# The two large spline convolutions of a graph network: who stores the gathered slots, who issues the window loads, and how many row buffers the last one has

### What does this kernel compute?

```python
def spline_conv(x, row, col, basis, idx, W, b):
    # out[i] = 1/|N(i)| * sum_{j in N(i)} sum_s b_s(u_ij) * x[j] @ W[k_s] + b
    z = jnp.einsum('ni,kio->nko', x, W).reshape(N * K, Fout)      # K = 125
    gathered = z[col[:, None] * K + idx]
    msg = jnp.einsum('es,eso->eo', basis, gathered)
    out = jax.ops.segment_sum(msg, row, num_segments=N)
    return out / jnp.maximum(deg, 1.0)[:, None] + b
...
h = elu(spline_conv(ones, row, col, basis, idx, stn1_w, stn1_b))
h = elu(spline_conv(h, row, col, basis, idx, stn2_w, stn2_b))        # the second
h = elu(h @ stn3_w + stn3_b)
t = h @ stn4_w + stn4_b
new_pseudo = jnp.clip(pseudo + t[col] - t[row], 0.0, 1.0)
basis2, idx2 = spline_basis(new_pseudo)
return spline_conv(x, row, col, basis2, idx2, conv_w, conv_b)        # the third
```

### What does the change do?

GpSimd only gathers; before it fills a slot again it waits until the slot's last store is done. SyncE waits for each slot's gathers, issues its store, waits until it has landed, and counts it in `done`. The window loads move from SyncE into ScalarE's stream: of the eight sums of a half-block four are taken, then the 16 loads (and the row of steps) of a later half-block are issued, then the other four sums are taken. In the second convolution the loads are for the half-block two ahead, as there are two buffers; the third has four buffers of rows, steps, basis and spread, and loads four half-blocks ahead, and the sides of the next block are made behind the loads.

```diff
+    bufs = 2 if moved is None else 4
...
-        rin = sb(f"{name}_rin", [P, 2, GW2, words])
+        rin = sb(f"{name}_rin", [P, bufs, GW2, words])
...
-        basis = sb(f"{name}_basis_sb", [P, 2, GW2, 25, 5])
-        spread = sb(f"{name}_spread_sb", [P, 2, GW2, feats, WN])
+        basis = sb(f"{name}_basis_sb", [P, bufs, GW2, 25, 5])
+        spread = sb(f"{name}_spread_sb", [P, bufs, GW2, feats, WN])
...
                 for u in range(RING):
+                    if not first:
+                        pool.wait_ge(stored[u], t * 16)
+                        pool.sem_inc(pool_turn, 1)
+                    if u == RING - 1 and not last:
+                        take_places(t + 1, 1 - h)
                     gather_slot(h, u)
-                    if u == 2 and not last:
-                        take_places(t + 1, 1 - h)
-                    if not (first and u == 0):
-                        store_slot(t if u else t - 1, (u - 1) % RING)
-                    if not (first and u < 2):
-                        slot_done(t if u >= 2 else t - 1, (u - 2) % RING)
...
+            with sp.Fori(0, turns) as t:
+                for u in range(RING):
+                    sp.wait_ge(gathered[u], t * (16 * slot) + 16 * slot)
+                    sp.sem_inc(sp_turn, 1)
+                    sp.dma_start(rows_v[:, bass.ds(t * tiles + u * slot, slot), :], ring[:, u, :, :]).then_inc(stored[u], 16)
+                    sp.wait_ge(stored[u], t * 16 + 16)
+                    sp.sem_inc(done, 1)
...
+                def load_half(b, v, q):
+                    r = (v * 2 + q) % bufs
+                    if q == 0:
+                        landed = act.value_load(need[0:1, bass.ds(b, 1)], min_val=1, max_val=slots)
+                        act.wait_ge(done, landed)
+                        act.sem_inc(act_turn, 1)
+
+                    act.wait_ge(spread_made, (o * NB + b) * (2 * pieces) + (q + 1) * pieces)
+                    act.sem_inc(act_turn, 1)
+                    for half_q in range(2):
...
+                        for w in range(G):
+                            act.dma_start(rin[:, r, half_q * G + w, :],
+                                          d.rows[bass.ds(offs[w], P), first_word:first_word + words])\
+                                .then_inc(loaded[r], 16)
...
                 def blocks_of(i, last=False):
...
+                    if moved is not None:
+                        for v in range(2):
+                            for q in range(2):
+                                take_sums(i * 2 + v, v, q, 0)
+                                if not last:
+                                    load_half(i * 2 + v + 2, v, q)
+                                if not (last and v):
+                                    make_sides(i * 2 + v + 1, q)
+                                take_sums(i * 2 + v, v, q, 1)
+                        take_blocks(i)
+                        return
+                    def take_half(v, q):
+                        take_sums(i * 2 + v, v, q, 0)
+                        if not (last and v):
+                            load_half(i * 2 + v + 1, 1 - v, q)
+                        take_sums(i * 2 + v, v, q, 1)
```

More of the change, by code:

```diff
@@ L869, in flow_conv @@
     pool_turn = sem(f"{name}_pool_turn")
-    sp_turn = sem(f"{name}_sp_turn")
-    loaded = [sem(f"{name}_loaded{q}") for q in range(2)]
+    sp_turn, act_turn = sem(f"{name}_sp_turn"), sem(f"{name}_act_turn")
+    loaded = [sem(f"{name}_loaded{r}") for r in range(2 if moved is None else 4)]
     seq = sem(f"{name}_seq")
@@ L928, in flow_conv @@
         if moved is not None:
-            trow = sb(f"{name}_trow", [P, 2, GW2 * WN, 4])
+            trow = sb(f"{name}_trow", [P, bufs, GW2 * WN, 4])
             tsel = sb(f"{name}_tsel", [P, GW2, WN, 3])
@@ L943, in _ @@
         def _(pool):
-            rows_v = d.rows[0:EP, first_word:HID].rearrange("(t p) w -> p t w", p=P)
             def take_places(t, h):
@@ L954, in gather_slot @@
                         in_offset=bass.IndirectOffsetOnAxis(ap=at[:, h, u, j:j + 1], axis=0)).then_inc(gathered[u], 16)
[L956 to L963, removed]
             def turn_of_slots(t, h, first=False, last=False):
@@ L984, in _ @@
             turn_of_slots(turns - 1, (turns - 1) % 2, last=True)
-            store_slot(turns - 1, RING - 1)
-            slot_done(turns - 1, RING - 2)
-            slot_done(turns - 1, RING - 1)
         @block.sync
@@ L998, in _ @@
             sp.dma_start(wsb[:, :, :], weight).then_inc(weight_loaded, 16)
[L1000 to L1031, removed]
+            rows_v = d.rows[0:EP, first_word:HID].rearrange("(t p) w -> p t w", p=P)
@@ L1038, in _ @@
             dve.sem_inc(added, 1)
-            dve.sem_inc(spread_made, 2 * pieces)
+            dve.sem_inc(spread_made, bufs * pieces)
             if moved is None:
@@ L1064, in deepen, with body @@
                     .then_inc(b_deep, 1)
-            def body(b, item, q):
+            def body(b, item, pair_item, v, q):
                 m = item * 2 + q
+                r = (v * 2 + q) % bufs
+                used = pair_item if bufs == 4 else item
                 def after_step(n):
@@ L1074, in make_spread @@
                         w = slice(k * 2, k * 2 + 2)
-                        dve.tensor_tensor(spread[:, q, w, :, :], bc(mark[:, q, w, :].unsqueeze(2), [P, 2, feats, WN]),
-                                          bc(rin[:, q, w, 0:feats].unsqueeze(3), [P, 2, feats, WN]), ALU.mult)\
+                        dve.tensor_tensor(spread[:, r, w, :, :], bc(mark[:, q, w, :].unsqueeze(2), [P, 2, feats, WN]),
+                                          bc(rin[:, r, w, 0:feats].unsqueeze(3), [P, 2, feats, WN]), ALU.mult)\
                             .then_inc(spread_made, 1)
-                        dve.wait_ge(spread_made, (m + 2) * pieces + k + 1)
+                        dve.wait_ge(spread_made, (m + bufs) * pieces + k + 1)
                 def make_mark():
@@ L1090, in make_basis @@
                     for w in (slice(0, G), slice(G, GW2)):
-                        dve.tensor_tensor(basis[:, q, w, :, :],
+                        dve.tensor_tensor(basis[:, r, w, :, :],
                                           bc(plane[:, q, w, :, :].rearrange("p g a b -> p g (a b)").unsqueeze(3),
@@ L1097, in make_basis @@
                             dve.wait_ge(basis_made, m * 2 + 1)
-                dve.wait_ge(loaded[q], (item + 1) * loads)
+                dve.wait_ge(loaded[r], (used + 1) * loads)
                 dve.wait_ge(summed, m * pieces + pieces)
-                dve.tensor_scalar(rel[:, :], rin[:, q, :, src_word], c.first[:, bass.ds(b, 1)], None, ALU.subtract)\
+                dve.tensor_scalar(rel[:, :], rin[:, r, :, src_word], c.first[:, bass.ds(b, 1)], None, ALU.subtract)\
                     .then_inc(seq, 1)
                 if moved is None:
-                    h = rin[:, q, :, src_word + 4:src_word + 19].rearrange("p w (k j) -> p w k j", j=5)
+                    h = rin[:, r, :, src_word + 4:src_word + 19].rearrange("p w (k j) -> p w k j", j=5)
                     make_plane(h)
@@ L1113, in body @@
                     return
-                dve.tensor_tensor(pos[:, q, :, :], rin[:, q, :, src_word + 1:src_word + 4], rin[:, q, :, feats:feats + 3],
+                dve.tensor_tensor(pos[:, q, :, :], rin[:, r, :, src_word + 1:src_word + 4], rin[:, r, :, feats:feats + 3],
                                   ALU.add).then_inc(seq, 1)
@@ L1120, in body @@
                                   bc(mark[:, q, :, :].rearrange("p g r -> p (g r)").unsqueeze(2), [P, GW2 * WN, 3]),
-                                  trow[:, q, :, 0:3], ALU.mult).then_inc(seq, 1)
+                                  trow[:, r, :, 0:3], ALU.mult).then_inc(seq, 1)
                 make_spread(0)
@@ L1154, in blocks_of @@
                                 earlier(scale, i, item, 1)
-                            body(i * 2 + v, o * NB + i * 2 + v, q)
+                            body(i * 2 + v, o * NB + i * 2 + v, item, v, q)
                     earlier(deepen, i, item, 2)
@@ L1170, in _ @@
         def _(pe):
-            pe.sem_inc(summed, 2 * pieces)
+            pe.sem_inc(summed, bufs * pieces)
             pe.wait_ge(weight_loaded, 16)
@@ L1201, in _, with body @@
                 pe.sem_inc(b_moved, 1)
-            def body(b, item, q):
+            def body(b, item, v, q):
                 m = item * 2 + q
+                r = (v * 2 + q) % bufs
                 for w in range(GW2):
@@ L1209, in body @@
                     if w % 4 == 0:
-                        pe.wait_ge(spread_made, (m + 2) * pieces + w // 2 + 2)
+                        pe.wait_ge(spread_made, (m + bufs) * pieces + w // 2 + 2)
                         pe.wait_ge(taken, item * (2 * pieces) + pp + 2)
                     last = pe.matmul(acc[pp % BANKS][:, (w % 2) * WN * feats:(w % 2 + 1) * WN * feats],
-                                     basis[:, q, w, :, :].rearrange("p a b -> p (a b)"),
```

(58 more changed lines are left out.)

### Where does the old version spend its time?

The page is one execution under the profiler, slowest core; times in us unless marked ns, Lnnn a source line. Parts: engine busy times, 40 slices in busy tenths (PEclk is TensorE's granted clock), DMA queues, the critical chain, the costliest instruction groups (busy, mean ns, idle before and its releaser), DMA issues. The chain is left out here.

```text
span 11353.9 us, 178091 instructions
## 1 busy us (share of the span) xinstructions
PE 5981.1 (53%) x38968; PEld 5122.2 (45%) x38968; DVE 7706.5 (68%) x17239; ACT 2997.7 (26%) x8407; POOL 7562.0 (67%) x7456
## 2 busy tenths in 40 slices
PE   3366666663765799999899455555555200000000
PEld 2355565553665577767777344444444100000000
DVE  9966666663776576667667466666665188888888
ACT  0022222221222344444444233333333001111111
POOL 5077777773000888888886688888885377777773
PEclk9977877776887899999999777777777555555555
DMA  1120000008222444444444333334333122222221
GB/s 45 34 77 3 3 3 3 3 3 9 30 31 38 95 94 95 94 94 95 93 94 89 50 61 61 61 60 62 60 60 56 25 57 57 57 57 57 57 63 44
DMA packets 1788555, 605.06 MB, mean 53 GB/s; under 512 B 1595943, under 2 KB 1729575, under 8 KB 1788260
## 3 DMA queue, kind: packets, MB, share of 16 engines
q1 hardware_dynamic: 1078132, 311.05, 14.5%
q0 software_dynamic: 255648, 274.30, 12.4%
q10 hardware_dynamic: 454736, 19.28, 3.3%
HBM read 430.75 MB, written 172.95 MB: 53 GB/s over the span
## 5 line engine op out<-in xcount | busy, mean ns | idle before, releaser
L1213 PE MATMUL c_acc<-c_spread_sb,c_basis_sb 128*125 128x256 f32 (+1 forms) x12544 | 2569.2, 375 | 1436.7 <-DVE c_basis_sb L1091 1101.0
L1213 PEld LDWEIGHTS c_acc<-c_spread_sb,c_basis_sb 128*125 128x125 f32 x12544 | 2274.8, 232 | 1702.5 <-issue 1482.2
L1605 POOL DMA_INDIRECT at_ring<-gat_table,at_place x1568 | 1655.0, 1055 | 701.6 <-issue 701.3
L1312 ACT ACTIVATE c_sums<-c_acc 125x512 f32<-125x512 f32 (+1 forms) x3136 | 1538.3, 491 | 1935.7 <-PE c_acc L1213 1888.8
L952 POOL DMA_INDIRECT c_ring<-hid_table,c_at x1568 | 1681.9, 1073 | 478.6 <-issue 439.7
L608 POOL DMA_INDIRECT rec<-rk_rec,rk_place x1568 | 1642.2, 1047 | 517.6 <-issue 469.3
L952 POOL DMA_INDIRECT c_ring<-feat_table,c_at x1568 | 1629.3, 1039 | 477.9 <-issue 460.6
L1075 DVE TENSOR_TENSOR c_spread_sb<-c_mark,c_rin 128x512 f32<-128x512 f32 (+1 forms) x3136 | 1747.3, 557 | 60.3
L1862 PE MATMUL gr_hps<-ident,gr_hs 128*32 128x128 f32 x98 | 29.8, 408 | 2148.4 <-DVE gr_xs L1696 2148.4
L1101 DVE TENSOR_SCALAR c_rel<-c_rin,first 128x16 f32<-128x16 f32 x392 | 104.0, 265 | 1332.5 <-DMA c_rin<-rows 603.2
L1862 PEld LDWEIGHTS gr_hps<-ident,gr_hs 128*32 128x32 f32 x98 | 6.3, 108 | 2162.7 <-DVE gr_xs L1696 2162.7
(11 more groups left out here) (356 smaller groups left out, 10079.7 us busy)
## 6 DMA issues: line engine op xcount, KB each, us to landing
c_rin<-rows SPq DMA_DIRECT2D x3136, 42.0 KB
c_rin<-rows SPq DMA_DIRECT2D x3136, 20.0 KB
rows<-c_ring POOLq DMA_DIRECT2D x392, 128.0 KB
rows<-rk_blank SPq DMA_DIRECT2D x112, 252.0 KB
rows<-c_ring POOLq DMA_DIRECT2D x392, 72.0 KB
rows<-at_ring SPq DMA_DIRECT2D x196, 144.0 KB
rec<-rk_rec,rk_place POOLq DMA_INDIRECT x1568
c_ring<-hid_table,c_at POOLq DMA_INDIRECT x1568
```

Source lines behind the costliest of these rows:

```text
L1213: last = pe.matmul(acc[pp % BANKS][:, (w % 2) * WN * feats:(w % 2 + 1) * WN * feats], basis[:, q, w, :, :].rearrange("p a b -> p (a b)"), ...
L1312: act.activation(sums[:, :, at:at + 2 * WN].rearrange("p f (k n) -> p k f n", n=WN), acc[pp % BANKS][:, 0:pair].rearrange("p (k f n) -> p ...
L1605: pool.indirect_dma_start(out=ring[:, u, j, :], out_offset=None, in_=d.gat_table, in_offset=bass.IndirectOffsetOnAxis(ap=place[:, u, j:j + ...
```

### What were the times without the change?

| what | value |
|---|---|
| time, median of three | 11371.41 us (11357.6 to 11372.22) |
| profiled execution: its time, its span | 11356.33 us, 11353.9 us |
| busy over the span: PE, DVE, ACT, POOL | 53%, 68%, 26%, 67% |
| gathers of the second convolution, first to last start | 3682.0 to 6198.7 us |
| gathers of the third, first to last start | 6282.3 to 8720.4 us |

### What was predicted before the run?

ScalarE's in-order stream was to bound both convolutions: issues, work and mix wait make 77 us a pair for 51.4 and 69 for 50, +1,250 and +930 us over 49 pairs, taken as 2,130; forecast 13,500 us, range 12,800 to 14,200.

### What happened to the run time?

The kernel now needs 24.5% more time.

The kernel after takes 14148.44 us (median of 8 runs, 14134.14 to 14149.87) against 11362.48 us (8 runs) of the kernel before on the same chips: ratio 1.2449, 95% interval 1.2436 to 1.2463, some 2,790 us slower. The two convolutions hold all of it. From the first gather of the second to the first gather of the third it was 2,600 us before and is 4,232 us (3685.4 to 7917.5 us); from there to the last TensorE product of the third it was 2,492 us and is 3,656 us.

A forecast was written before the change was run, and what follows sets the result against it.

The forecast's parts named there:

- GpSimd set the pace before: Both convolutions before the change: GpSimd's gathers and stores bound a pair, 51.4 us in the second, 50 us in the third.
- the gathers would speed up: GpSimd in the second convolution: without 8 stores a pair, it could do a pair in about 43 us instead of 51.4.
- issues, sums and the wait for the mix add up: ScalarE's stream in both convolutions: 77 us a pair for 51.4 in the second, 69 for 50 in the third.
- a surcharge for slower issues on ScalarE: ScalarE's load issues: 0.38 us each against SyncE's 0.33 us, adding some 3 us a pair.
- the step itself: The whole change over both convolutions: +1,250 us and +930 us over 49 pairs, taken as 2,130 us in all.
- The other side: ScalarE's issues mostly run beside activations and inside waits; GpSimd's shorter turn sets the pace, near 10,700 us; faster 0.05.
- four buffers do not shorten an in-order stream: Third convolution: its four buffers give ScalarE's stream no relief, so the pair stays at 69 us.

### Why was the prediction right, and what was mis-sized in it?

The cause of the measured slowdown is that ScalarE works through its stream in order: the 64 window loads of a pair of blocks, at 0.56 us each, were put between the sums that TensorE waits for, and so add to ScalarE's sums and to its wait for the mix instead of running beside them. With half of these loads left out the kernel took 12398.78 us instead of 14148.44 us, 0.56 us less for each load (some 0.03 to 0.04 us of it for the loop's shorter body, if that is worth there what writing the loop out was); with one of the pair's four bursts moved to where ScalarE waits for the mix anyway it took 13497.77 us.

- That GpSimd set the pace before, with gathers and stores at 51.4 us a pair in the second convolution and 50 us in the third, is shown for the third. With only the stores taken off GpSimd (and given to ScalarE), and the loads left with SyncE, the third convolution fell from 2,492 to 2,219 us and the kernel to 11168.2 us, ratio 0.981. For the second it rests on the trace of the kernel before, where from 4000 to 6000 us SyncE waited 394.7 us for GpSimd's count of stored slots and GpSimd some 30 us for transfers. No run confirms it there: with the stores moved the second became 78 us longer, since ScalarE, which issued them, stands still for the mix, and GpSimd then waited 274.6 us of 2,000 us for its full slots to be stored.
- That the gathers would speed up was right (1.33 us each after 1.61 us) and worth nothing: with the stores put back on GpSimd and the loads kept with ScalarE the kernel took 14151.04 us, ratio 1.243, as with them moved.
- That issues, sums and the wait for the mix add up was right. The prediction put a pair of the second at 39 + 3 for the issues, 21.5 for ScalarE's work and 13.7 for the mix, 77 us. Of the 1,500 us from 4000 us on, with 566 sums or 17.7 pairs (32 sums to a pair), ScalarE spent (511.0 + 150.7)/17.7 = 37.4 us of a pair in bursts, 352.80/17.7 = 19.9 us at work, 15.8 us waiting for the mix, and 202.8/17.7 = 11.5 us waiting for TensorE between sums: 84.6 us, and the pair took 84.8 us.
- The mis-sized term is that last one. The prediction named TensorE's four banks as the reason why the times add up, but took the sums as ScalarE's work alone and put nothing for what follows when the banks are full. TensorE stops in every burst and starts again only as ScalarE frees the banks; ScalarE then waits for it in the other half of the sums. That and a slower mix (15.8 us for 13.7) are 13.6 us of a pair, against some 6 us by which the issues and the work were put too high; 3 us of these were a surcharge for slower issues on ScalarE, which did not show. In the third convolution it is the same: 69 us were put down, and of 74.7 us measured (1,400 us, 600 sums, 18.75 pairs) 169.9/18.75 = 9.1 us are such waits. In the mean 3.9 us of the 11.5 and 2.6 us of the 9.1 fall at the turn of ScalarE's loop, where TensorE was ready and which has a cause of its own (below). With the loop written out the waits for TensorE were still 191.7/17.5 = 11.0 us a pair in the second, and 134.8/19.5 = 6.9 us in the third.
- So the step itself was put at 2,130 us and was some 2,790 us. The time of 14148.44 us lies just inside the range of 12,800 to 14,200 us about 13,500 us. The mechanism was right; that the range held the time owes something to luck, since the issues and the work had been put too high by nearly half of what was left out.
- The other side, issues that run beside the activations and inside the waits, was wrong for the order that the change chose: the loads of a pair all stand ahead of its wait for the mix. Where one burst was moved behind the sums, it did run inside the wait for the mix, which fell from 15.8 to 5.4 us in the second.
- That four buffers do not shorten an in-order stream was not tried by itself beside ScalarE's loads. In the kernel before, the four buffers alone gave a ratio of 1.0003.

VectorE's long waits for rows in the profile after (694.0 us in 1,500) were a consequence. Issuing a quarter of the loads still later made the kernel faster, so it was not their landing that set the pace.

That the bursts were as long on ScalarE (8.4 to 9.3 us for 16) as on SyncE (9.0 us) is what the whole sum stands on. The Trainium skill, page "Trainium Kernel Development and Optimization", section "Key Constraints", says that transfers issued from several engines all run on the same 16 engines, and that issuing from several only saves the sequencer's issue time. No run here tests the shared engines; on the issue time the traces agree, in the direction that the change overlooked: the issue time went to the sequencer that the sums need, and SyncE's was left with 8 stores a pair.

### What carries over to other kernels?

An engine's share of busy time says nothing about how many issues it can take: ScalarE was 26% busy, and 64 issues a pair still made it the engine that sets the pace. Add up its work for a pair, the number of issues times the measured length of one, and every wait in its stream, and compare the sum with the pair's time. Count also the wait for an engine that the issues have brought to a stop. Issues of an engine that also empties banks belong where that engine waits anyway, not between the steps that another engine waits for. And when a change has two halves, price each: here taking the stores off GpSimd by itself, with ScalarE issuing them, gave a ratio of 0.981, and the loads' half cost over 2,700 us.

### What did the runs show of the hardware that was not expected?

**Loops that outgrow the instruction store.** In the second convolution of the kernel after, ScalarE took the first sum of a pair 3.66 us after the last work of the pair before, though TensorE was ready: four sums then came at once. The instruction queue moved 4.04 MB in 493 packets, where the kernel before had this:

```profile
q14 instruction: 26, 0.21, 0.0%
```

With half of the loads left out, and so a shorter body, it was 0.24 MB and a wait of 0.88 us; with the loop written out 2.07 MB and 1.01 us. The Trainium skill, page "Runtime: NRT & Kernel Launch", section "Instruction fetch mechanics", says that most engines hold 32 KiB of instructions, fetched ahead in order in blocks of 16 KiB, and that a taken branch out of these has to wait for a fetch. The traces agree: (493 - 26)/98 is close to 5 packets of 8.2 KB for each pair, 39 KB, so the body does not fit. The page takes the cost for a reason to write loops out; here that was worth 80 to 120 us of 14,148 us, and nothing in the second convolution.

**TensorE's clock after pauses.** Over long windows the granted clock fell from 0.96 to 0.82 in the second convolution and from 0.77 to 0.66 in the third. TensorE now waits in each burst, 431.8/71 = 6.1 us on average and up to 8.7 us. Windows of one pair of the second convolution, from the end of TensorE's work in one burst into the sums behind the next (us; busy us and instructions of PE, PEld, DVE, ACT, POOL; granted clock, DMA share, GB/s):

```profile
5024.00:5032.00 8.00, 2.98 (x15) 2.29 (x13) 0.00 (x0) 0.00 (x0) 6.11 (x8) 0.99 0.56 109
5033.50:5038.30 4.80, 3.73 (x9) 2.99 (x10) 2.69 (x5) 2.84 (x6) 3.89 (x4) 0.50 0.35 69
5038.40:5041.00 2.60, 2.60 (x13) 2.20 (x13) 2.50 (x5) 1.78 (x3) 1.96 (x2) 0.95 0.35 60
5041.30:5049.00 7.70, 3.01 (x14) 1.97 (x12) 3.02 (x5) 0.00 (x0) 6.32 (x7) 0.99 0.58 110
5049.50:5056.00 6.50, 4.97 (x12) 3.96 (x13) 4.08 (x7) 4.74 (x12) 5.20 (x5) 0.52 0.41 76
```

TensorE stood still for 7.6 us, up to 5034.57 us; the granted clock was 0.50 behind that, the lower of its two levels (1.2 GHz), and 0.95 from 5038.4 us on. The last two windows show it again: the next stop, of 6.72 us, ended at 5051.03 us, and the clock was 0.52 around that. In ScalarE's timeline the two sums in the first slow stretch come 1.71 us apart (5036.68 and 5038.39), the last two before the next burst 0.86 us apart. So a pause cost twice here, once by itself and once in the work behind it; it is part of the 11.5 us that ScalarE waits for TensorE between sums. The slower mix fits this: of one pair's 128 mix products

```profile
5086.15 15.83 PE L1190 MATMUL c_mix<-c_sums,c_w 125*64 125x256 f32 x128 [6.95 <-ACT c_sums L1308]
```

the first 3.8 us, behind a stop of 6.95 us, ran at a granted clock of 0.52 and the rest at 1.00. In the kernel before a pair's mix, with no stop in front, took 14.03 us at 1.00.
